# Another order of ScalarE's row sums and exponentials at the start of the second half's attention

**Trace summary.** One profiled execution on the slowest core, in us unless ns is written; L12 is line 12 of the kernel. 1 busy time (PEld: TensorE's weight loads), 2 busy tenths in 40 slices (PEclk: granted clock), 3 DMA queues, 4 the chain that ended last, 5 costly groups with the idle time before them and its releaser, 6 DMA issues.

```text
span 199.0 us, 2645 instructions; the slowest of 8 cores (192.6 to 199.0 us)
## 1 busy us (share of the span) xinstructions
PE 177.9 (89%) x936; PEld 97.0 (49%) x936; DVE 154.3 (78%) x286; ACT 105.0 (53%) x148; POOL 28.7 (14%) x35
## 2 busy tenths in 40 slices
PE   7988799999799989699999999999999789679981
PEld 7876245387544324223434444354565686335430
DVE  0045789866999799039998999889799869999984
ACT  2002663594699587697880587470450254786110
POOL 4001000048401040002002000110101330810000
PEclk9999999999999999969999999999999969999998
DMA  4999997000061929830904600000000000000023
GB/s 122 244 333 338 211 126 215 26 1 6 0 216 46 380 76 321 315 139 26 388 8 163 262 2 0 0 0 0 3 0 0 0 0 3 0 0 0 2 102 114
DMA packets 6703, 20.84 MB, mean 105 GB/s; under 512 B 737, under 2 KB 1058, under 8 KB 6690
## 3 DMA queue, kind: packets, MB, share of 16 engines
q0 software_dynamic: 2976, 11.53, 16.1%
q1 hardware_dynamic: 3282, 8.06, 15.5%
q10 hardware_dynamic: 432, 1.07, 1.7%
HBM read 19.55 MB, written 1.05 MB: 104 GB/s over the span
## 4 chain that ended last, share of the span: by engine, by line
PE 37%; DVE 12%; issue 3%; ACT 3%; POOL 2%; DVEq 0%; POOLq 0%
PE bank L316 37%; DVE TST L1058 2%; POOL TRSTD L1349 2%; DVE XA L1114 1%; DVE AM L1127 1%; DVE EXPS_MORE L1108 1%; DVE W1M L1086 1%; ACT QT_RAW L713 1%; DVE XN L1081 1%; DVE BIG L1172 1%; ACT EXPS_MORE L708 1%; DVE EXPS_MORE L1123 1%; ACT BIG L657 1%; DVE TMV L1062 0%; ACT MSG L686 0%
## 5 line engine op out<-in xcount | busy, mean ns | idle before, releaser
L1023 DVE TENSOR_REDUCE NMAX<-bank 128x4 f32<-128x512 f32 x32 | 20.4, 683 | 4.5 <-PE bank L316 4.4
L316 PE MATMUL bank<-BIG 128*128 128x256 f16 (+1 forms) x96 | 19.4, 310 | 2.7 <-DVE KV L970 1.0
L316 PE MATMUL bank<-EARLY,XN 128*128 128x512 f16 x96 | 21.5, 379 | 0.1
L657 ACT ACTIVATE BIG<-bank,SCALE 128x512 f32<-128x512 f32 x32 | 19.8, 679 | 2.3 <-PE bank L316 2.1
L316 PE MATMUL bank<-BIG,QT_RAW 128*128 128x512 f16 x64 | 14.5, 379 | 2.2 <-ACT QT_RAW L713 2.2
L316 PEld LDWEIGHTS bank<-BIG 128*128 128x128 f16 x96 | 8.3, 97 | 14.9 <-ACT BIG L657 4.0
L316 PE MATMUL bank<-MSG,W1M 128*128 128x512 f32 x32 | 14.7, 592 | 0.0
L1043 DVE RECIPROCAL SUMS<-bank 128x512 f32<-128x512 f32 x4 | 13.4, 3354 | 1.7 <-PE bank L316 1.7
L316 PEld LDWEIGHTS bank<-EARLY,XN 128*128 128x128 f16 x96 | 9.3, 98 | 10.5 <-issue 0.3
L316 PE MATMUL bank<-H,W2T 128*128 128x512 f32 x32 | 14.2, 595 | 0.0
L894 DVE BATCH_NORM_STATS2 ST<-XA 128x6 f32<-128x512 f32 x4 | 2.6, 686 | 12.8 <-DMA XA<-in_x 12.8
(11 more groups left out here) (204 smaller groups left out, 339.5 us busy)
## 6 DMA issues: line engine op xcount, KB each, us to landing
EARLY<-in_ident_t POOLq DMA_DIRECT2D x2, 2048.0 KB, 10.8
BIG<-in_wu_t POOLq DMA_DIRECT2D x2, 1024.0 KB, 6.7
BIG<-in_wd_t POOLq DMA_DIRECT2D x2, 1024.0 KB, 6.2
XA<-in_x ACTq DMA_DIRECT2D x2, 512.0 KB, 11.1
EARLY<-in_ctx_t SPq DMA_DIRECT2D x2, 512.0 KB, 10.9
EARLY<-in_ctx_in SPq DMA_DIRECT2D x1, 1024.0 KB, 18.0
QT_RAW<-in_wg_t POOLq DMA_DIRECT2D x1, 1024.0 KB, 14.2
EXPS_MORE<-in_wg_t POOLq DMA_DIRECT2D x1, 1024.0 KB, 16.2
```

The costliest lines, as they stand in the source:

```text
L316: return nc.tensor.matmul(dst, l, r, start=first, stop=last, **kw)
L657: nc.scalar.activation(PT[:, z % 2, p % GP, e, :], src[:], ACT.Exp, scale=SCALE[:]).then_inc(done, 1)
L1023: nc.vector.tensor_reduce(NMAX[:, t:t + 2, 2 * p:2 * p + 2], src[:].rearrange("p (t e k) -> p t e k", t=2, k=LAND), AX_X, ALU.max, negate= ...
```

**Timings so far.**

- time, median (lowest): 201.24 us (198.84)
- profiled execution: its own time, span of its slowest core (core 2): 200.78 us, 199.0 us
- spans of cores 0 to 7: 198.0, 195.2, 199.0, 192.6, 195.9, 192.9, 193.4, 195.9 us
- busy on core 2: TensorE, VectorE, ScalarE, GpSimd: 177.9 (89%), 154.3 (78%), 105.0 (53%), 28.7 us (14%)
- granted TensorE clock, mean of a core, lowest and highest: 0.979 (core 2), 0.998 (core 4)

**Task.**

```python
x = x + tanh(g_xattn[0]) * L0_xattn(layernorm(x), ctx)   # 16 heads, keys and values projected to 128 landmarks
                                                          # softmax, merge, 2-layer MLP with batch norm and relu
x = x + tanh(g_ffn[0])   * einsum('bsd,ed->bse', layernorm(x), identity)   # a full 1024 x 1024 weight
x = x + tanh(g_xattn[1]) * L1_xattn(layernorm(x), ctx, ctx)                # linear attention, 8 heads
x = x + tanh(g_ffn[1])   * L1_ffn(layernorm(x))                            # int8-valued gate, up and down weights
```

**Patch.** The four row sums of the identity weight move behind exponentials of the second half's first pairs; nothing else is altered.

```diff
                 exps(0, p)
                 if p >= PAIRS - 2:
                     high_xn(p - PAIRS + 2, 1)
-            weight_rows(IDENTITY_OF, 0)
             exps(1, 0)
             shift(3)
+            exps(1, 1)
+            weight_rows(IDENTITY_OF, 0)
+            exps(1, 2)
             weight_rows(IDENTITY_OF, 1)
-            exps(1, 1)
-            exps(1, 2)
-            weight_rows(IDENTITY_OF, 2)
             exps(1, 3)
             relu(0, 0)
+            weight_rows(IDENTITY_OF, 2)
             weight_rows(IDENTITY_OF, 3)
             weight_rows(GATE_OF, 0)
             weight_rows(GATE_OF, 1)
```

**Effect.** The kernel now needs 0.62% more time.

| | before | after |
|---|---|---|
| time, median (lowest), 20 executions each | 199.34 us (198.28) | 200.12 us (199.24) |
| ratio after to before, 95% interval | | 1.0062 (1.0042 to 1.0082) |
| profiled execution: its time, its slowest core | 200.78 us, 199.0 us | 199.78 us, 198.0 us |
| spans of cores 0 to 7 in it | 198.0, 195.2, 199.0, 192.6, 195.9, 192.9, 193.4, 195.9 us | 195.2, 196.2, 197.0, 194.3, 198.0, 195.5, 197.1, 196.3 us |

The change costs 0.6%, about 1.2 us, a small loss that is clear of the noise. The ratio is of the fast executions alone; the medians also hold some slow ones, in which cores of a die have a lower clock (up to 222.44 us before, 209.61 us after). The 201.24 us given ahead as the time before was the median of the first three of these twenty (198.84, 201.24 and 222.44 us).

A forecast was written before the change was run, and what follows sets the result against it. ScalarE's instruction order from about 75 us was taken to bound the slowest core: core 2 falls from 199.0 to about 197.4 us, core 0 rises from 198.0 to 198.7, so 201.24 becomes 200.9 us; likely 199.0 to 203.2 us.

The forecast's parts named there:

- the size on each core: Fifth pair's start, 15.8 us after second pair's scores: core 2 1.6 us won, core 0 0.7 lost, core 3 2.5 lost.
- a loss of 2.5 us: Core 3: the fifth pair's exponentials start at 89.7 us instead of 87.19.
- ScalarE's 15.5 us: ScalarE behind second pair's scores: three pairs of exponentials, six row sums, one relu (1.27, 1.91 less 0.1 overlap each, about 0.7).
- the carrier: VectorE's weight chain hangs on the last identity row sum, shifts like the fifth pair; VectorE and TensorE then full to the end.
- The slowest core gains 0.3 us: Whole kernel: core 2 from 199.0 to about 197.4 us, core 0 from 198.0 to 198.7; 201.24 becomes 200.9 us.
- the 198.7: End of core 0 after the change, in us, up from 198.0, its fifth pair starting 0.7 us later.
- The low clock: TensorE's slow rate, 1.7 us in core 2's sums, could come back where the change gives TensorE new waits.
- the bad case (205.4 us): Identity weight lands early on all cores, each pays core 3's 2.5 us, and TensorE's slow rate returns (1.7 us).

**Why the prediction was wrong, and where it was right.**

The main cause of the loss: VectorE can sum the identity weight's row sums only when the last one is done, and the new order lets ScalarE begin all four of them only behind the second pair's scores, which TensorE gives 5.2 us after the first pair's in either kernel. ScalarE waits empty for 3.41 us there and for 2.75 us ahead of the first pair, and in each of these gaps a row sum had run. The sum of the row sums comes 12.27 us after those scores instead of 9.07, VectorE is full for the next 19 us, and TensorE's message part of the first layer begins 32.28 us after the scores on every core, against 29.58 us on a core whose weight landed in time. Moving row sums 0 and 1 alone behind the second and third pair's exponentials gave the same 32.28 us and 200.78 us. Moving row sum 2 alone behind the fourth pair's gave 30.47 us on a core with a timely weight and 200.26 us (ratio to the kernel before 1.0036, 1.0005 to 1.0066), but its place changes nothing more once 0 and 1 have moved. In the changed kernel, putting row sum 0 alone back gave 30.95 us and 199.02 us, no longer distinguishable from the kernel before (ratio 0.9981, 0.9947 to 1.0015).

Only about 1.2 of these 2.7 us reach the time (ratio 1.0062, 1.0042 to 1.0082), because the time is the slowest core's, and in the kernel before several cores were already late, in the profiled execution the two slowest among them: they waited for the identity weight's DMA with exponentials queued behind. From the second pair's scores to that message part it was between 29.57 and 33.75 us on the eight cores of the profiled execution before, 30.8 us on average, and is 32.27 to 32.30 us after. With row sums that read data landed long before, the kernel before lost that wait and took 0.7% less, while in the changed kernel the distance did not move; the two then lie about 1.8 us apart. Why not the whole 2.7 us is not shown: in its profiled execution three of eight cores of the first one waited for the gate weight instead, and a kernel without either wait was not run.

Point by point:

- Right: the size on each core. The prediction gave the fifth pair's exponentials 15.8 us after the second pair's scores; it is 15.9 us on all eight. It gave a core with a timely weight a loss of 2.5 us; it is 2.7. Both have some luck in them. The terms named for ScalarE's 15.5 us add up to 15.1; it took 15.46 us (73.25 to 88.71 on core 3), because a 0.2 us read of the accumulator stands behind each row sum and the next instruction starts 1.89 us after the row sum did. And VectorE's sum came 3.2 us later; 0.5 us of that was free, as TensorE, still at earlier matmuls, kept the last message waiting 0.65 us before and 0.15 us after.
- Half right: the carrier. It counted six row sums ahead of the fifth pair's exponentials and said that VectorE's chain shifts alike. What carries the loss is VectorE's sum of the four identity ones: the message part begins 20.0 us after it on all eight cores of the changed kernel, and also on seven of eight cores each with row sum 2 alone moved and with row sum 0 put back. With the gate weight's two cut to 2 columns in the changed kernel, the fifth pair came 15.7 us after the scores all the same, the message part stayed at 32.27 us after the scores and the time at 200.82 us.
- Wrong, and the step that failed: "core 2 goes from 199.0 to about 197.4 us ... The slowest core gains 0.3 us: 201.24 becomes 200.9 us". It took the slowest core of one execution for the slowest core of the kernel. In that execution row sum 2 waited longest for its weight on core 2 (3.20 us) and, after TensorE's 2.08 us gap, the 16 matmuls of stage 2's sum behind that gap ran at the low clock (3.58 us instead of 1.92), which none of the other seven had. Over 26 and 18 other executions of the kernel before, in two sets, the slowest core took 197.6 and 198.4 us on average, not 199.0; for the changed kernel it is 198.45 us over 19, and the forecast was 198.7. The time it started from, 201.24 us, was the median of three executions; over twenty it is 199.34 us. So the slowest core after was forecast within 0.3 us and the one before set 0.6 to 1.4 us too high, and a loss looked like a gain of 0.3 us. That the 198.7 came so near is in part luck: it was core 0's, whose scores came late (76.15 us) and whose end was slow; in the profile after core 0 took 195.2 us and core 4 was the slowest with 198.0. What made the slowest core of the other executions slow is not known, as they have no trace.
- The low clock, which was to return in the bad case (205.4 us), did not in the profiled execution: those 16 matmuls take 1.92 or 1.93 us on all eight cores after.

The Trainium skill says in "Trainium Architecture — The Big Picture", section "Inside one NeuronCore", that each engine has its own instruction stream and the engines meet only through semaphores; by that, an instruction that waits for a late input delays everything behind it on its engine, and nothing else directly. The trace agrees on both sides: 3.20 us behind the DMA on core 2 before, 3.41 us behind TensorE after.

**What to carry to other kernels.**

When a time is that of the slowest of several cores, read the core that an order helps and the core that it hurts, and compare the change with the usual slowest core, from all executions, not with the one that a single profile caught. Work that needs only a DMA that has landed belongs in an engine's gaps ahead of an input that cannot come earlier; before moving it behind, ask which chain waits for its last piece. And shorten the suspected piece once: the two gate row sums stood in the way by count, and cutting them gained nothing.

**What the runs showed of the hardware.**

A gap of 2 us on TensorE sometimes brings the low clock and sometimes not, on the same work. After the change, cores 4 and 6 of one execution both wait about 2.05 us for ScalarE ahead of the same 16 matmul records. TensorE on core 4:

```profile
160.24 2.07 PE L316 MATMUL bank<-KV,EXPS_MORE 128*128 128x132 f32 x16 [2.05 <-ACT EXPS_MORE L699]
```

On core 6:

```profile
158.12 3.28 PE L316 MATMUL bank<-KV,EXPS_MORE 128*128 128x132 f32 x16 [2.04 <-ACT EXPS_MORE L699]
```

The windows of core 6 show the granted clock (the column before the last two) at 0.87 and 0.79 as means of stretches at the 2.4 and the 1.2 GHz level (it is 0.50 from 159.20 to 162.00 us), where core 4 has 1.00 in both:

```profile
155.00:160.00 5.00, 2.96 (x21) 2.79 (x20) 3.82 (x9) 2.76 (x3) 3.65 (x2) 0.87 0.00 0
160.00:165.00 5.00, 5.00 (x31) 4.16 (x30) 4.28 (x11) 2.50 (x3) 0.00 (x0) 0.79 0.01 3
```

This is why the way from the message part of the second half's first layer (`layer1_message(1,0)`) to a core's end has two lengths, about 89.1 and 90.4 us, in both kernels: the six cores on which these matmuls take 2.56 to 3.71 us have 90.3 to 90.4 us, the ten on which they take 2.07 us have 89.0 to 89.3. The Trainium skill says in "TensorE: Matmul & The Clock Gate", section "What's actually happening", that the clock knows two levels and that the moment of the switch varies between runs; core 6 shows the two levels (1.00 and 0.50), and cores 4 and 6 that the fall comes on one and not on the other.
